# A selective-scan stage with two pairs: the second pair's delta made during the first pair's scans

## The diff under test

For the second pair, the projection is done in pieces of 512 tokens: in chunk c of the first pair (c from 1) TensorE projects piece c - 1 in step 3 into the PSUM bank that y has left, ScalarE writes its relu into `DEL` and its absolute value into `DU`, and in step 4 the exponential. Piece 7 follows behind the last chunk. The logarithm stays behind the last chunk. The second pair's first B and C are spread in steps 4 to 7 of the first pair's last chunk. On VectorE the adds and the products for `DU` are interleaved, y of the first pair's last chunk comes behind them, and TensorE's first spreads wait for the first quarter of `DU` alone, in both pairs. ScalarE's loop over the chunks is written out.

```diff
--- before.py
+++ after.py
@@ -274,6 +274,7 @@
         dt_relu = sem("dt_relu")
         dt_exp = sem("dt_exp")
         dt_log = sem("dt_log")
+        dt1_ps = sem("dt1_ps")
         delta_ready = sem("delta_ready")
         du_ready = sem("du_ready")
         bc_ps = sem("bc_ps")
@@ -674,24 +675,36 @@
                         act.activation(ch(SZ[p], q - NQ), pq(i % 4), ACT.Silu).then_inc(silu_ready, 1)
                 for p in range(NPAIR):
 
-                    k = b * (NPAIR * NQ) + p * NQ
+                    n_dt = b * (NQ + NTC)
+                    if p == 0:
+                        for q in range(NQ):
+                            act.wait_ge(dt_ready, n + (q + 1))
+                            act.activation(ch(DU, q), pq(q), ACT.Abs, bias=v("dt_b")).then_inc(dt_abs, 1)
+                        for q in range(NQ):
+                            act.wait_ge(dt_abs, n_dt + (q + 1))
+                            act.activation(ch(DU, q), ch(DU, q), ACT.Exp, scale=-1.0).then_inc(dt_exp, 1)
                     for q in range(NQ):
-                        act.wait_ge(dt_ready, k + (q + 1))
-                        act.activation(ch(DU, q), pq(q), ACT.Abs, bias=v("dt_b")).then_inc(dt_abs, 1)
-                    for q in range(NQ):
-                        act.wait_ge(dt_abs, k + (q + 1))
-                        act.activation(ch(DU, q), ch(DU, q), ACT.Exp, scale=-1.0).then_inc(dt_exp, 1)
-                    for q in range(NQ):
-                        act.wait_ge(dt_exp, k + (q + 1))
+                        act.wait_ge(dt_exp, n_dt + ((q + 1) if p == 0 else NQ + 2 * (q + 1)))
                         act.activation(ch(DU, q), ch(DU, q), ACT.Ln, bias=1.0).then_inc(dt_log, 1)
+
+
+
+                    def dt_act(c, bank):
+                        act.wait_ge(dt1_ps, b * NTC + (c + 1))
+                        act.activation(ch(DEL, c, TC), PS[:, bank, :], ACT.Relu, bias=v("dt_b"))
+                        act.activation(ch(DU, c, TC), PS[:, bank, :], ACT.Abs, bias=v("dt_b")).then_inc(dt_abs, 1)
+
+                    def dt_exp_act(c):
+                        act.wait_ge(dt_abs, n_dt + NQ + (c + 1))
+                        act.activation(ch(DU, c, TC), ch(DU, c, TC), ACT.Exp, scale=-1.0).then_inc(dt_exp, 1)
 
                     def bc_act(tk, par, i, bank):
 
                         act.wait_ge(bc_ps, tk * 4 + (i + 1))
                         act.activation((BS, CS)[i // 2][:, par, i % 2, :], PS[:, bank, :], ACT.Copy).then_inc(bc_copied, 1)
 
-                    def chunk_act(tk, par, first=False, last=False):
-                        if first:
+                    def chunk_act(tk, c_now, par, first=False, last=False):
+                        if first and p == 0:
                             for i in range(4):
                                 bc_act(tk, par, i, BC_FIRST[i])
                         for k in range(NS // 2):
@@ -705,17 +718,19 @@
                                     if not first or c >= 2:
                                         act.wait_ge(dbu_pool, tk * len(BY_POOL) + (c - 1))
                                     act.activation(du_copy(c), dU[s % 2], ACT.Copy).then_inc(du_copied, 1)
-                            if k >= 4 and not last:
+                            if k == 3 and p == 0 and not first:
+                                dt_act(c_now - 1, 6 - par)
+                            if k == 4 and p == 0 and not first:
+                                dt_exp_act(c_now - 1)
+                            if k >= 4 and (p == 0 or not last):
                                 bc_act(tk + 1, 1 - par, k - 4, 6 - par)
+                        if last and p == 0:
+                            dt_act(c_now, 4)
+                            dt_exp_act(c_now)
 
                     t0 = b * (NPAIR * NTC) + p * NTC
-                    chunk_act(t0, 0, first=True)
-                    with act.Fori(0, (NTC - 2) // 2) as two:
-                        i = two * 2
-                        for par in (1, 0):
-                            c = 1 if par else 2
-                            chunk_act(t0 + c + i, par)
-                    chunk_act(t0 + (NTC - 1), 1, last=True)
+                    for c in range(NTC):
+                        chunk_act(t0 + c, c, c % 2, first=(c == 0), last=(c == NTC - 1))
                 norm_act(act, norm, l0_norms(b, 3), DEL, DU, v("eps"))
                 affine_act(act, norm, l0_norms(b, 3), DEL, lambda q: ch(H, q), ACT.Identity, v("ln_w"), v("ln_b"), lnout_ready)
                 norm_act(act, norm, l0_norms(b, 4), DEL, DU, v("eps"))
@@ -930,29 +945,35 @@
                     dve.wait_ge(xnorm_ready, n + (q + 1))
                     dve.scalar_tensor_tensor(ch(XN, q), ch(H, q), v("skip"), ch(XN, q), ALU.mult, ALU.add)\
                         .then_inc(inp_ready, 1)
+
+                def y_dve(tk, tok, par, p):
+
+                    dve.wait_ge(summed, (tk + 1) * NS)
+                    dve.wait_ge(gated, tk + 1)
+                    dve.scalar_tensor_tensor(yv[:, :], XIN[p][:, bass.ds(tok, TC)], v("d_skip"), PS[:, 5 + par, :],
+                                             ALU.mult, ALU.add).then_inc(yv_ready, 1)
+
                 for p in range(NPAIR):
                     k = b * (NPAIR * NQ) + p * NQ
-                    for q in range(NQ):
-
-                        dve.wait_ge(dt_abs, k + (q + 1))
-                        dve.tensor_scalar(ch(DEL, q), pq(q), v("dt_b"), 0.0, ALU.add, ALU.max).then_inc(dt_relu, 1)
+                    t0 = b * (NPAIR * NTC) + p * NTC
+                    if p == 0:
+                        for q in range(NQ):
+
+                            dve.wait_ge(dt_abs, b * (NQ + NTC) + (q + 1))
+                            dve.tensor_scalar(ch(DEL, q), pq(q), v("dt_b"), 0.0, ALU.add, ALU.max).then_inc(dt_relu, 1)
                     for q in range(NQ):
                         dve.wait_ge(dt_log, k + (q + 1))
-                        dve.wait_ge(dt_relu, k + (q + 1))
+                        if p == 0:
+                            dve.wait_ge(dt_relu, n + (q + 1))
                         dve.tensor_tensor(ch(DEL, q), ch(DEL, q), ch(DU, q), ALU.add).then_inc(delta_ready, 1)
-                    for q in range(NQ):
-                        dve.wait_ge(delta_ready, k + (q + 1))
-                        dve.tensor_tensor(ch(DU, q), ch(DEL, q), ch(XIN[p], q), ALU.mult).then_inc(du_ready, 1)
+                        if q:
+                            dve.wait_ge(delta_ready, k + q)
+                            dve.tensor_tensor(ch(DU, q - 1), ch(DEL, q - 1), ch(XIN[p], q - 1), ALU.mult).then_inc(du_ready, 1)
+                    dve.wait_ge(delta_ready, k + NQ)
+                    dve.tensor_tensor(ch(DU, NQ - 1), ch(DEL, NQ - 1), ch(XIN[p], NQ - 1), ALU.mult).then_inc(du_ready, 1)
+                    if p:
+                        y_dve(t0 - 1, (NTC - 1) * TC, 1, 0)
                     dve.memset(state[:, 0:1], 0.0).then_inc(state_zero, 1)
-                    dve.wait_ge(du_ready, k + NQ)
-                    t0 = b * (NPAIR * NTC) + p * NTC
-
-                    def y_dve(tk, tok, par):
-
-                        dve.wait_ge(summed, (tk + 1) * NS)
-                        dve.wait_ge(gated, tk + 1)
-                        dve.scalar_tensor_tensor(yv[:, :], XIN[p][:, bass.ds(tok, TC)], v("d_skip"), PS[:, 5 + par, :],
-                                                 ALU.mult, ALU.add).then_inc(yv_ready, 1)
 
                     def chunk_dve(tk, tok, par, first=False, last=False):
 
@@ -991,7 +1012,7 @@
                                                        state[:, 0:1] if first else hs[s][:, TC - 1:TC],
                                                        ALU.mult, ALU.add).then_inc(scanned, 1)
                             if k == 2 and not first:
-                                y_dve(tk - 1, tok - TC, 1 - par)
+                                y_dve(tk - 1, tok - TC, 1 - par, p)
 
                     chunk_dve(t0, 0, 0, first=True)
                     with dve.Fori(0, (NTC - 2) // 2) as two:
@@ -1000,7 +1021,7 @@
                             c = 1 if par else 2
                             chunk_dve(t0 + c + i, i * TC + c * TC, par)
                     chunk_dve(t0 + (NTC - 1), (NTC - 1) * TC, 1, last=True)
-                    y_dve(t0 + (NTC - 1), (NTC - 1) * TC, 1)
+                y_dve(b * (NPAIR * NTC) + (NPAIR * NTC - 1), (NTC - 1) * TC, 1, 1)
                 for q in range(NQ):
                     dve.wait_ge(outp_ready, n + (q + 1))
                     dve.tensor_tensor(ch(XN, q), ch(XN, q), pq(q), ALU.add).then_inc(cat_ready, 1)
@@ -1350,16 +1371,18 @@
                     mm.then_inc(inproj_ready, 2)
                 pe.wait_ge(silu_ready, b * (4 * NQ) + 4 * NQ)
                 for p in range(NPAIR):
-                    if p:
-
-                        pe.wait_ge(yv_ready, b * (NPAIR * NTC) + p * NTC)
-                    project(w_dt[:, :], XIN[p], lambda q: None, dt_ready)
+                    if p == 0:
```

(35 more changed lines are left out.)

## The program it belongs to

```python
x_dbl = xin @ x_proj_w.T
dt, Bm, Cm = jnp.split(x_dbl, [R, R + N], axis=-1)
delta = jax.nn.softplus(dt @ dt_proj_w.T + dt_proj_b)
A = -jnp.exp(A_log)
dA = jnp.exp(delta[..., None] * A)
dBu = delta[..., None] * Bm[:, :, None, :] * xin[..., None]
def step(h, inp):
    dA_t, dBu_t, C_t = inp
    h = dA_t * h + dBu_t
    y = jnp.einsum('bdn,bn->bd', h, C_t)
    return (h, y)
...
y = jnp.transpose(ys, (1, 0, 2)) + D_skip * xin
out = y * jax.nn.silu(z) @ out_proj_w.T
```

## The kernel as it stood

| | |
|---|---|
| measured | 5320.34 us (5312.17 to 5322.31) |
| profiled execution | 5330.48 us, span 5328.6 us |
| VectorE busy | 3437.9 us (65%) |
| TensorE busy | 4165.5 us (78%) |
| ScalarE busy | 2309.1 us (43%) |
| GpSimd busy | 1602.6 us (30%) |
| scans, L990 (4 groups) | 280.3 + 275.1 + 274.6 + 274.2 us |
| granted TensorE clock | 0.909 of full speed |

### Profiler output for the unedited kernel

The page is one execution under the profiler, slowest core; times in us unless marked ns, Lnnn a source line. Parts: engine busy times, 40 slices in busy tenths (PEclk is TensorE's granted clock), DMA queues, the critical chain, the costliest instruction groups (busy, mean ns, idle before and its releaser), DMA issues.

```text
span 5328.6 us, 89402 instructions
## 1 busy us (share of the span) xinstructions
PE 4165.5 (78%) x31512; PEld 2006.9 (38%) x31512; DVE 3437.9 (65%) x3394; ACT 2309.1 (43%) x3107; POOL 1602.6 (30%) x1542
## 2 busy tenths in 40 slices
PE   4786887777777868778688499999999996866667
PEld 1311123111232111331112366666666665533353
DVE  3598975799865989559897344455445441578642
ACT  1455632655425555245563244444444440244420
POOL 0096940587702969108694000000000000000000
PEclk8898998898988989899899799999999995788778
DMA  5000010000010000100001622222222228000008
GB/s 136 0 1 0 1 33 32 1 1 1 17 48 1 1 1 1 64 0 1 0 1 32 247 86 84 80 87 87 80 80 84 80 75 202 17 1 1 0 1 316
DMA packets 163599, 263.99 MB, mean 50 GB/s; under 512 B 16609, under 2 KB 117089, under 8 KB 158497
## 3 DMA queue, kind: packets, MB, share of 16 engines
q1 hardware_dynamic: 163360, 260.93, 14.9%
HBM read 163.90 MB, written 96.99 MB: 49 GB/s over the span
## 4 chain that ended last, share of the span: by engine, by line
PE 56%; DVE 17%; issue 11%; ACT 7%; DMA 5%; SPq 1%; DVEq 1%; POOL 1%; ACTq 0%; POOLq 0%
PE PS L1366 9%; PE PS L1525 8%; PE PS L1497 8%; PE PS L406 4%; PE PS L1373 4%; PE PS L1361 3%; DVE XB L990 3%; DVE G L1048 3%; PE PS L1316 2%; PE PS L1478 2%; PE PS L1344 2%; PE PS L1548 2%; ACT PS L700 2%; DVE HT L916 2%; DVE dBu L966 2%
## 5 line engine op out<-in xcount | busy, mean ns | idle before, releaser
L1245 POOL TENSOR_TENSOR hc<-XB,CS 128x512 f32<-128x512 f32 x512 | 556.5, 1093 | 1246.3 <-DVE XB L990 1238.4
L700 ACT ACTIVATE PS<-PS,a_neg 128x512 f32<-128x512 f32 x1024 | 634.4, 658 | 634.6 <-PE PS L1366 634.6
L1366 PE MATMUL PS<-DEL,sel 32*128 32x512 f32 x2048 | 615.1, 674 | 345.4 <-ACT dus L707 144.0
L1497 PE MATMUL PS<-VP,M 64*128 64x256 f32 x8192 | 633.7, 295 | 93.6 <-DVE G L1048 38.0
L753 ACT ACTIVATE G<-PS 128x1024 f32<-128x1024 f32 x544 | 563.7, 1062 | 318.1 <-PE PS L1497 311.4
L1048 DVE COPY G<-PS 128x1024 f32<-128x1024 f32 x480 | 574.1, 1223 | 129.9 <-PE PS L1497 127.9
L1366 PE MATMUL PS<-DU,sel 32*128 32x512 f32 x2048 | 621.1, 681 | 22.1 <-DVE DU L945 22.1
L1497 PEld LDWEIGHTS PS<-VP,M 64*128 64x128 f32 x8192 | 529.8, 186 | 224.6 <-issue 69.4
L1373 PE MATMUL PS<-hc,sel 128*32 128x512 f32 x2048 | 549.1, 619 | 23.0 <-POOL hc L1245 23.0
L1245 POOL TENSOR_TENSOR hc<-HT,CS 128x512 f32<-128x512 f32 x512 | 551.8, 1093 | 8.7 <-DVE HT L990 4.2
L1366 PEld LDWEIGHTS PS<-DEL,sel 32*128 32x128 f32 x2048 | 166.3, 192 | 808.3 <-issue 584.9
(11 more groups left out here) (261 smaller groups left out, 6144.9 us busy)
## 6 DMA issues: line engine op xcount, KB each, us to landing
p_scratch<-PT SPq DMA_DIRECT2D x64, 512.0 KB, 2.9
PL<-p_scratch SPq DMA_DIRECT2D x32, 1024.0 KB, 5.0
XB<-in_x_dram SPq DMA_DIRECT2D x8, 2048.0 KB, 7.7
uf_scratch<-SU SPq DMA_DIRECT2D x4, 4096.0 KB, 17.9
UW<-uf_scratch SPq DMA_DIRECT2D x128, 128.0 KB, 2.7
yf_scratch<-YS SPq DMA_DIRECT2D x64, 256.0 KB, 2.2
YL<-yf_scratch SPq DMA_DIRECT2D x8, 2048.0 KB, 23.0
UF<-in_weight_dram SPq DMA_DIRECT2D x14, 1024.0 KB, 14.2
```

The lines of the kernel that those rows point to most:

```text
L700: act.activation(dA[s % 4], dA[s % 4], ACT.Exp, scale=a_neg[:, s:s + 1]).then_inc(da_ready, 1)
L1245: pool.tensor_tensor(hc[:, s % HD, :], hs[s], CS[:, par, seq(s), :], ALU.mult)\
L1366: pe.matmul(bank, spread_of[rows, s // 4, :], src[rows, c * TC:(c + 1) * TC], start=True, stop=True).then_inc(done, 1)
L1497: mm = pe.matmul(PS[:, 2 * (t % RING) + r, h * 2 * SLOTS:(h + 1) * 2 * SLOTS], M2[rows, 2 * t + h, :], VP[rows, part, :], start=(part == 0 ...
```

## On the chip

The kernel now needs 1.6% less time.

| | before | after |
|---|---|---|
| measured, median | 5321.22 us (5312.17 to 5322.31) | 5235.77 us (5228.98 to 5244.11) |
| profiled execution | 5330.48 us, span 5328.6 us | 5234.18 us, span 5232.4 us |
| VectorE busy | 3437.9 us | 3416.0 us |
| TensorE busy | 4165.5 us | 4145.1 us |
| ScalarE busy | 2309.1 us | 2326.9 us |

The ratio is 0.9844, with a 95% interval of 0.9826 to 0.9862: 85.5 us less (73 to 93 us). (The median of before is that of four runs here; 5320.34 us is that of the first three.)

What follows compares the result with a forecast made beforehand. The prediction took VectorE as the bound where the change acts. Gains of 83 us between the pairs and 8 us at first-pair starts, less 7 us in the chunks, gave 84 us off: 5236 us, range 5216 to 5260.

Steps and rivals of the forecast that it cites:

- the gain between the pairs: Last scan to second pair's first product: with the preparation moved, the product starts 20.8 us earlier, 83 us over four images.
- the cost in the chunks: Seven chunks of each first pair take in ScalarE work and one matmul: 0.25 us per chunk, 28 times, 7 us.
- Where the change acts VectorE is the limit: In the steady scans VectorE was taken as the bound: busy 25.75 of 26.00 us, ScalarE 15.49, TensorE 21.05.
- The start of the first pair gets 2 us shorter in each image, 8 us: First pair's start: first DU spreads no longer wait for the last DU product, about 2 us per image, 8 us.
- The strongest way to the other side: First pair's chunks: inserted work delays spreads and exponentials, 4 us per chunk, 112 us, giving 5341 us; slower had chance 0.03.
- the prediction's argument from 10.5 free us: First pair's chunks: ScalarE has 10.5 us free per chunk, against 1.9 us of added work in seven chunks.
- Its argument that the projection falls into a wait for a product: First pair's chunks: the added matmul waits for y, behind which the next spreads already wait; only 0.25 us counted per chunk.

## Afterwards

### Why the prediction was right

The forecast was 5236 us, in a range of 5216 to 5260, and 5235.77 us was measured. The sum of its terms was 84 us, the measured gain is 85.5 us (73 to 93). Two of the terms were off: the gain between the pairs was put 8 us too high and the cost in the chunks 7 us too high. These errors cancel, so it is luck that the forecast meets the median within 1 us; that the time lies in the range is not.

**The main cause** is that the projection, relu, absolute value and exponential of the second pair no longer stand between the pairs, where VectorE, the engine that sets the pace of the scans, had to wait for them. From the last scan to the next product the four images took 127.97 us together before and 53.02 us after. With this move alone, and the order of the tail as before, the kernel took 5257.45 us beside 5318.47 us for the kernel before on the same chip, and the four spaces 64.05 us. With the order of the tail alone (adds and products interleaved, TensorE's first spreads behind the first quarter) it took 5306.39 us, and the spaces 114.98 us. So in the spaces the move is worth 63.9 us, the order 13.0 us, and both 74.95 us. Of the 13.0 us, 9.0 are a wait of 2.25 us in each space that is gone; most of the rest is not the edit's, since TensorE's projection in the four spaces took 31.5 us in that profile and 36.0 us in that of the kernel before. Putting the first B and C of the second pair back between the pairs left the time where it was (5237.11 us).

**Where the change acts VectorE is the limit: right.** It is busy 25.66 of 25.91 us in a first pair's chunk before and after.

**The space between the pairs shrinks by 20.8 us in each image, 83 us in all: right in kind, 8 us too much.** This is the step that was mis-sized, in two ways. The space of the first image, 33.41 us, was counted four times, while the four measured 33.41, 29.47, 33.36 and 31.73 us (5.7 us less together); TensorE's 16 projection matmuls took 10.20, 7.13, 10.16 and 8.52 us in them. The rows show the granted clock over these stretches at 0.66, 0.72, 0.66 and 0.67 of the full 2.4 GHz, so the projection ran partly at the lower level of 1.2 GHz, for longer in some images than in others. And the new space was put at 12.65 us but is 13.26 us (2.4 us over four images). In it the load of the logarithm's table begins 1.1 us behind the last scan and not 0.15 us, mainly because the last piece's projection stands behind the last B and C matmul: with B and C back between the pairs the relu started 1.2 us earlier against the last scan, and each space was 1.2 us shorter. The rest of the space took 0.4 us less than counted.

**The start of the first pair gets 2 us shorter in each image, 8 us: right.** From the first logarithm to the first product the four measured 7.6 us less together.

**The work in the chunks costs 0.25 us each, 7 us: right in kind, 7 us too much, as the time is zero.** The first pairs' scans took 833.95 us before and 833.77 us after, with one projection matmul and three ScalarE operations more in each of seven chunks. The projection (a matmul in two passes, 1.12 us) runs mostly while VectorE makes the product that the next spreads wait for: these start 1.84 us behind y (the output of the chunk before) where it was 1.54 us. The exponentials that follow start 3.10 us behind y where it was 2.69 us, and the first ends 0.73 us ahead of its scan where it was 1.13 us, so VectorE never waits for it.

**The strongest way to the other side** was a stretch of 4 us per chunk, by inserted work that holds back the exponentials, to 5341 us. It did not occur, but it was near. With relu and absolute value done three times, four ScalarE operations more per chunk, the exponentials started 5.37 us behind y and VectorE waited 1.68 us for them in each chunk. Each chunk grew by 2.3 us where TensorE's granted clock stayed at 1.00, and by 3.7 us in the mean, as in two thirds of them the clock fell. The kernel took 5339.48 us, more than the kernel before, though ScalarE is idle for 9 us of each chunk of the full change. The change fits because at that place 1.13 us lay between the exponential and its scan, of which it used 0.4, and not because ScalarE's share of the chunk is low: the prediction's argument from 10.5 free us did not carry. Its argument that the projection falls into a wait for a product held, but for 0.3 us.

The measured terms (74.95, 7.6 and about 0) give 82.6 us. The trace shows 79.6 us at the end of the last scan, as the norm and projection stages between the images took some 4 us more in this run and the second pairs' scans 1.1 us less. The rest up to 85.5 us lies within the interval of 73 to 93 us.

**The table load.** The Trainium skill (ScalarE: Activation LUTs, section "What ACT_TABLE_LOAD costs") gives 1283 ns for the load and about 2.66 us for a whole switch. The trace agrees with the first: 1.28 us. It shows 1.31 us, not 2.66, from the end of the exponential at 474.89 to the start of the logarithm at 476.20, and the measurement decides.

### What to carry to other kernels

A preparation that stands serially between two stages of a saturated engine is worth moving into the stage even when most of its time belongs to other engines: the gain is the serial stretch, and it is read from the saturated engine's last and next instruction. Read that stretch at every place where it recurs, not once. Whether the receiving stage can take the work is decided by the slack behind the very instruction where it is put (1.13 us here, of which 0.73 was left), not by the engine's idle time over the stage. Compare the granted clock too when the stage gets longer.

### What the runs showed of the hardware that was not expected

A VectorE add and a GpSimd multiply, both with two inputs in SBUF, held each other up. In the kernel with the move but y ahead of the adds, the gate (GpSimd's product of y with silu of z), which y releases, took 2.24 to 2.28 us instead of 1.27, and one add 2.29 us instead of 1.22, in every one of the four spaces; the pair took nearly the time of both, one behind the other. With y behind the adds no add took over 1.23 us and no gate over 1.28 us. The Trainium skill (SBUF — State Buffer, section "Who interferes with whom") says that a VectorE instruction with two SBUF inputs contends with a GpSimd instruction that reads SBUF; the trace agrees. By placing y last the change avoids this loss of 1.07 us per image, which nobody had counted. In the kernel before, no gate and no add were stretched either, as the adds came long after the gate.

Work added on ScalarE also brought TensorE's clock down. In the one profile of the kernel with relu and absolute value done three times, eight of 24 distances from y to y in the first pairs took 28.2 us at a granted clock of 1.00, and the others 29.4 us at 0.94, 31.0 us at 0.89 and, once, 34.0 us at 0.80, with the same count of matmuls in each; in the kernels before and after all 24 took 25.9 us at 1.00. In one of the chunks of 31.0 us TensorE had a granted clock of 0.50, its lower level of 1.2 GHz, for 6.0 us, and was busy all that time. Ahead of it TensorE had waited 1.61 us for ScalarE, as it also did in a chunk that kept the full clock; what made the difference stays open. A VectorE product waited 2.64 us for the slower spreads.
